# Gate logits inside the second gather, register tables in rows of 16, the experts' bias on VectorE and their rows added into the output

## The chip, the core and the metric

The kernel runs on one core of a Trainium2 chip. A core has TensorE (PE, with its weight loads listed as PEld), VectorE (DVE), ScalarE (ACT), GpSimd (POOL) and SyncE (SP), each with an instruction queue of its own that runs in order; they meet only through semaphores. Transfers are issued from SP's queue (direct) and from POOL's (indirect: one row of a table for each index). The metric is the device time in microseconds of one execution; a kernel is compared by the median of several.

## What is computed

The reference is four residual blocks over 3125 nodes of 256 features, with 50000 edges sorted by destination. Only the last two matter here:

```python
x = x + _L1_gnn_ref(_layernorm(x), edge_index, ...)   # GIN, two layers
x = x + _L1_ffn_ref(_layernorm(x)[None], ...)[0]      # mixture of 8 experts

# end of the GIN, after the rows of 512 are summed over the edges
h = relu(h @ W2a + b2a);  out = h @ W2b + b2b
# mixture
gate_logits = xf @ Wg + bg
top_w, top_i = top_k(gate_logits, 2);  top_w = softmax(top_w)
for e in range(8):
    h = gelu(xf @ W1[e] + b1[e])
    out = out + w_dense[:, e:e+1] * (h @ W2[e] + b2[e])
```

## The kernel before

Everything is one program of phases (`Phase`: a set of semaphores and a block; at its end all engines meet at a barrier and the semaphores are cleared). The nodes stand in 25 blocks of 128; `c.x` holds them on the chip throughout. The phases in order: `edges` (sorting tables), `spread_rows` (gather of the first layer), `reduce_net` (sums of the first layer, and its product), `route0` and `ffn0` (first mixture), `gather_gin1`, `gather_gin2`, `gate1`, `experts1`.

**`reduce_net`** runs 25 turns of R = 9 windows. SP loads the rows of a window with one direct transfer whose start it has in a register; VectorE marks which row belongs to which node (`mark`, three windows at once), TensorE sums (L815), VectorE adds the sum to the block it belongs to (`add`), whose number is in a register too. So each turn begins, on SP at L742 and on VectorE at L921, with a load of nine registers from a table in SBUF, `c.start[1]` or `c.blkno[1]`, at element `i * R`. VectorE's queue in a turn is written out by hand: three adds of the turn before, the register load, a mark, three adds, `finish` (the norm's reciprocal and shift, after ScalarE's root), a mark, three adds, the mark of the next turn, `measure` (adds the product to `c.x` and takes its statistics; its block number is one more register, loaded from `c.order[1]`).

**`gather_gin1` and `gather_gin2`** share `Gather`: 26 turns of 16 windows. POOL issues one indirect transfer a window (L1371) into 16 row buffers; before the first and the ninth window of a turn it waits for `ready`, which VectorE gives in `prepare` (L1391 copies eight columns of indices, L1394 marks eight windows). TensorE sums a window (L1383) into one of four PSUM banks, VectorE adds it to its block (L1403). `gather_sums` is VectorE's order in a turn: `prepare` of the first half, the second eight adds of the turn before, a load of 16 registers (L1575), `after`, `prepare` of the second half, the first eight adds. In `gather_gin2` TensorE has the product of a finished block between windows 4 and 9 (`network`), ScalarE the copy and the Relu for it, and VectorE's `after` adds the product to `c.x` (L1698), adds the bias row `bo` (L1700) and takes the statistics (L1703). At the end of the phase come the mean and variance of all 25 blocks (L968), one root on ScalarE (L963) and one reciprocal.

**`gate1`** normalizes the 25 blocks on VectorE (L1878) into `pay`, which SP stores to `dram.tok`; POOL copies each block (L1795), TensorE transposes it (L1809), ScalarE copies it out (L1850), TensorE multiplies it with the gate (L1816), VectorE adds the gate's bias (L1884). Then VectorE alone, but for two short products on TensorE, works out the top two, their weights and each token's place among 56 tiles of 128 (from L987 to L1946). SP's queue meanwhile copies `c.x` to `dram.acc`, loads the experts' first weights (`c.e1`, eight transfers of 1 MB), sends the second bias, split in three bf16 parts on ScalarE and VectorE, through DRAM into `c.eb`, and loads the first bias as columns (L1784).

**`experts1`** takes 56 tiles. POOL fetches the rows four tiles ahead; TensorE transposes them, makes the first product of a tile (L2023) and the second of the tile before (L2037), to which one short product with the bias parts adds the bias (L2040); ScalarE has the Gelu; VectorE copies the next weights (L2095) and scales the result by the token's weight (L2102); POOL adds the rows to `dram.acc` (L2129), each scatter after the one before has landed. Last, SP copies `dram.acc` to `out` (L1995).

Of the kernel before, what the change touches and what calls it, by code (L numbers as in the profile page):

```python
# [138 lines left out]
def edges(nc, sh, c, dram, src, dst, weight, x):  # L139
# [5 lines left out]
    with Phase(nc) as cx:  # L145
# [87 lines left out]
        def _(v):  # L233
# [7 lines left out]
            v.memset(pick[:, :], 0.0)  # L241
            after(v.memset(one[:, :], 1.0))
# [100 lines left out]
            def table(k):  # L343
# [5 lines left out]
                v.tensor_copy(c.blkno[k][:, :], psB[:, k, 0:m])  # L349
                v.tensor_copy(c.order[k][:, 2:], psB[:, k, m:m + NB])  # L350
                v.wait_ge(begun, k + 1)
                v.tensor_scalar(c.start[k][:, :], startf[:, k, 0:m], float(sh.E), None, ALU.min)
# [346 lines left out]
def reduce_net(nc, sh, c, dram, w0):  # L699
# [6 lines left out]
    with Phase(nc) as cx:  # L706
# [31 lines left out]
        def _(s):  # L738
            regs = [s.alloc_register(f"sp_r{j}") for j in range(R)]

            def turn(i):
                s.load(regs, c.start[1][0:1, bass.ds(i * R, R)])  # L742
                at = [s.snap(r, min_val=0, max_val=sh.E) for r in regs]
# [125 lines left out]
        def _(v):  # L869
            regs = [v.alloc_register(f"ve_r{j}") for j in range(R)]  # L870
# [25 lines left out]
            def measure(i):  # L896
                b = block_of(v, reg, i)
# [16 lines left out]
            def turn(i, last=False):  # L914
# [6 lines left out]
                v.load(regs, c.blkno[1][0:1, bass.ds(i * R, R)])  # L921
# [645 lines left out]
def gather_sums(v, m, regs, after=None, late=None):  # L1567


    def turn(i):  # L1570
# [7 lines left out]
        m.prepare(v, i, 1)  # L1578
        for j in range(m.H):
            m.add(v, regs, i, j)  # L1580
# [8 lines left out]
    with v.Fori(3, m.turns) as i:  # L1589
        turn(i)  # L1590
    for j in range(m.H, U):
        m.add(v, regs, m.turns - 1, j)
    if after:
        after(m.turns - 1)
        after(m.turns)


def gather_gin2(nc, sh, c, table, b2a, w2b, b2b):


    D, NB, H = sh.D, sh.NB, sh.HG
    HC = H // P
    with Phase(nc) as cx:
# [4 lines left out]
        w, bh, bo = sb("w", [P, HC, D], F32), sb("bh", [P, HC], F32), sb("bo", [P, D], F32)  # L1608
        hin, hT = sb("hin", [P, H], F32), sb("hT", [P, H], F32)
        psT, psO = ps("psT", [P, 512]), ps("psO", [P, 512])  # L1610
        names = ("w_in", "picked", "turned", "act", "down", "taken", "step")
        w_in, picked, turned, act, down, taken, step = (sem(n) for n in names)
        root = Root(cx, c, sh)
# [3 lines left out]
        def _(s):  # L1617
            with nc.allow_non_contiguous_dma(reason="a few hundred biases"):
                s.dma_start(w[:, :, :], w2b.rearrange("(k p) n -> p k n", p=P)).then_inc(w_in, 16)
                s.dma_start(bh[:, :], b2a.rearrange("(h p) -> p h", p=P)).then_inc(w_in, 16)  # L1620
                s.dma_start(bo[:, :], b2b.partition_broadcast(P)).then_inc(w_in, 16)
# [6 lines left out]
        def _(t):  # L1628
            t.sem_inc(act, 1)
            t.sem_inc(taken, 2)  # L1630

            def rows_in(i):
                if isinstance(i, int) and i == 2:
                    t.wait_ge(w_in, 48)
# [6 lines left out]
            def last(i, z):  # L1641
# [3 lines left out]
                for k in (2 * z, 2 * z + 1):  # L1645
                    ins = t.matmul(psO[:, 0:D], hT[:, k * P:(k + 1) * P], w[:, k, :], start=(k == 0), stop=(k == HC - 1))
# [584 lines left out]
```

## Time and profile before

| | us |
|---|---|
| median of three executions | 2828.72 (2827.46 to 2830.38) |
| the profiled execution, its own time | 2829.7 |
| its span, first to last instruction | 2827.9 |
| busy: PE / PEld | 2325.3 / 1540.2 |
| busy: DVE / ACT / POOL | 1297.1 / 799.0 / 1513.4 |

The span is smaller than the time of the same execution by 1.8 us, which lie before the first and behind the last instruction. Busy shares are means over phases with different limits, so they say little here; the phases have to be read one by one, from the timeline, from the waits and from the groups of instructions by line. In a timeline row stand the start, the duration, the engine, the line, the operation and tiles, the count of merged instructions and, in brackets, how long the engine had been idle and what released it.

### The profile page before, as it was taken

The numbers are of one execution on the slowest core, as the hardware profiler recorded it, in microseconds if no ns is written. First come the engines' busy times: TensorE is split into PE (matmuls) and PEld (weight loads), VectorE is DVE, ScalarE is ACT, GpSimd is POOL, SyncE is SP. The second block draws the span as 40 slices with busy tenths as digits, with TensorE's granted clock in tenths as the row PEclk, the third lists the DMA queues.
The fourth block names the chain that finished last, engine by engine and source line by source line (L and its number), as shares of the span: only waits on it lengthen the run. The fifth ranks groups of instructions, "written<-read, shape, count | busy, mean of one in ns | idle before, by whom it ended". The sixth has DMA issues, their size and how long they took to land. (4 is left out here: it accounts for less than half of the span.)

```text
span 2827.9 us, 51203 instructions
## 1 busy us (share of the span) xinstructions
PE 2325.3 (82%) x10461; PEld 1540.2 (54%) x10462; DVE 1297.1 (46%) x3598; ACT 799.0 (28%) x2273; POOL 1513.4 (54%) x1602
## 2 busy tenths in 40 slices
PE   4688777766888699688888887999999756999997
PEld 1244444435666588366666652333333245888886
DVE  6433333334666323444444434777777543222221
ACT  4655555550111256212222220000000011333332
POOL 1677777772111111477777765777777411444442
PEclk7666767778999799799999999999999957999998
DMA  2233333335777200343444355777777664222223
GB/s 58 57 100 100 99 100 102 104 95 180 207 217 214 63 12 19 112 117 116 120 116 120 116 100 166 208 208 208 208 208 209 142 214 131 36 35 34 33 35 70
DMA packets 221630, 338.39 MB, mean 120 GB/s; under 512 B 99738, under 2 KB 131310, under 8 KB 221510
## 3 DMA queue, kind: packets, MB, share of 16 engines
q0 software_dynamic: 83968, 229.76, 29.4%
q1 hardware_dynamic: 137346, 107.60, 13.3%
q10 hardware_dynamic: 260, 0.40, 0.1%
q8 instruction: 22, 0.36, 0.1%
q14 instruction: 34, 0.28, 0.0%
HBM read 261.27 MB, written 82.87 MB: 122 GB/s over the span
## 5 line engine op out<-in xcount | busy, mean ns | idle before, releaser
L1371 POOL DMA_INDIRECT g_grows<-table,g_idx x832 | 790.7, 950 | 319.7 <-issue 173.7
L1383 PE MATMUL g_psA<-g_grows,g_hot 128*128 128x256 f32 (+1 forms) x1664 | 704.6, 525 | 136.4 <-DMA g_grows<-table,g_idx 108.5
L1383 PEld LDWEIGHTS g_psA<-g_grows,g_hot 128*128 128x128 f32 x1664 | 273.9, 194 | 486.1 <-DVE agg L1403 201.5
L690 POOL DMA_INDIRECT spread_rows<-pay,placei x416 | 407.5, 980 | 139.9 <-issue 84.5
L1403 DVE TENSOR_TENSOR agg<-g_psA,agg 128x512 f32 x416 | 287.0, 690 | 126.9 <-PE g_psA L1383 81.3
L578 DVE TENSOR_SCALAR hot<-row,base,rec_w 128x128 bf16<-128x128 f32 x416 | 148.5, 357 | 323.0 <-DMA spread_rows<-pay,placei 304.5
L1403 DVE TENSOR_TENSOR xn<-g_psA,xn 128x256 f32 x416 | 176.1, 423 | 262.0 <-PE g_psA L1383 237.9
L620 PE MATMUL psG<-xs,hotT 128*128 x1248 | 262.4, 355 | 14.7 <-ACT pay L665 3.9
L815 PE MATMUL r_psA<-r_rows,r_hot 128*128 128x256 f32 x900 | 219.7, 389 | 66.5 <-DVE r_hot L883 60.2
L2129 POOL DMA_INDIRECT sums<-e_y,token_to x56 | 125.6, 2243 | 255.7 <-DVE e_y L2102 247.7
L665 ACT ACTIVATE pay<-psG,rec_w 128x256 f32<-128x256 f32 x416 | 195.3, 475 | 113.3 <-PE psG L620 94.0
L815 PEld LDWEIGHTS r_psA<-r_rows,r_hot 128*128 128x128 f32 x900 | 166.1, 192 | 108.8 <-issue 39.9
L2023 PE MATMUL e_psH<-e_xT,e_w 128*128 128x128 f32 x1792 | 216.1, 279 | 2.4 <-ACT e_xT L2064 2.4
L2037 PE MATMUL e_psY<-e,e_hT 128*128 x896 | 204.9, 382 | 7.7 <-DMA e<-in_L_ffn_W_dram 7.7
L2023 PEld LDWEIGHTS e_psH<-e_xT,e_w 128*128 128x128 f32 x1792 | 205.5, 193 | 9.5 <-ACT e_xT L2064 3.0
L2076 ACT ACTIVATE e_hT<-e_psH,eb 128x128 f32<-128x128 f32 x448 | 128.0, 369 | 288.5 <-PE e_psH L2023 288.5
L611 PE MATMUL psH<-identb,hot 128*128 128x128 bf16 x416 | 99.0, 258 | 117.5 <-DVE hot L578 103.2
L620 PEld LDWEIGHTS psG<-xs,hotT 128*128 128x128 bf16 x1248 | 130.0, 105 | 105.5 <-issue 83.5
L2037 PEld LDWEIGHTS e_psY<-e,e_hT 128*128 128x128 f32 x896 | 167.3, 192 | 28.8 <-issue 7.9
L2102 DVE TENSOR_SCALAR e_y<-e_psY,token_weight 128x256 f32<-128x256 f32 x56 | 27.1, 484 | 322.2 <-PE e_psY L2040 322.2
L611 PEld LDWEIGHTS psH<-identb,hot 128*128 128x128 bf16 x416 | 43.3, 109 | 185.4 <-DVE hot L578 136.7
L659 ACT COPY hotT<-psH 128x128 bf16<-128x128 bf16 x416 | 101.6, 268 | 121.4 <-PE psH L611 113.4
(333 smaller groups left out, 2765.8 us busy)
## 6 DMA issues: line engine op xcount, KB each, us to landing
r_rows<-spread_rows SPq DMA_DIRECT2D x225, 257.0 KB, 2.9
e<-in_L_ffn_W_dram SPq DMA_DIRECT2D x16, 1024.0 KB
g_grows<-table,g_idx POOLq DMA_INDIRECT x832, 3.6
rec_w<-records SPq DMA_DIRECT2D x416, 2.0 KB
spread_rows<-pay,placei POOLq DMA_INDIRECT x416, 2.5
table<-g_out SPq DMA_DIRECT2D x25, 256.0 KB
sums<-x SPq DMA_DIRECT2D x1, 3200.0 KB
tokens<-x_pay SPq DMA_DIRECT2D x5, 640.0 KB
```

The lines of the kernel that those rows point to most:

```text
L578: v.tensor_scalar(hot[:, j, :], c.row[:, :], c.base[0][:, w], c.rec[:, w, 1], ALU.add, ALU.is_equal).then_inc(hot_done, 1)
L611: t.transpose(psH[:, j % 2, 0:P], hot[:, j, :], c.identb[:, :]).then_inc(turned, 1)
L620: ins = t.matmul(psG[:, j % 2, 0:D], hotT[:, j, :], c.xs[:, bass.ds(blk, 1), q, :], start=(q == 0), stop=(q == 2))
L665: a.activation(pay[:, j, 0:D], psG[:, j % 2, 0:D], ACT.Copy, scale=c.rec[:, bass.ds(U * i + j, 1), 2]).then_inc(pay_done, 1)
L690: g.indirect_dma_start(dram.spread, bass.IndirectOffsetOnAxis(ap=place[:, j:j + 1], axis=0), pay[:, j, :], None, bounds_check=sh.E - 1, oo ...
L815: ins = t.matmul(psA[:, j % B, 0:D], hot[:, j, o, :], rows[:, j, o, 0:D], start=(o == 0), stop=(o == 1))
L1371: g.indirect_dma_start(m.rows[:, j, :], None, m.table, bass.IndirectOffsetOnAxis(ap=m.idx[:, j:j + 1], axis=0)).then_inc(m.row_in[j], 16)
L1383: t.matmul(m.psA[:, j % m.B, 0:m.F], m.hot[:, j, :], m.rows[:, j, :], start=True, stop=True).then_inc(m.summed, 1)
L1403: v.tensor_tensor(a, m.psA[:, j % m.B, 0:m.F], a, ALU.add).then_inc(m.added, 1)
L2023: ins = t.matmul(psH[:, q, f * P:(f + 1) * P], w1[:, j % 2, k, (4 * q + f) * P:(4 * q + f + 1) * P], xT[:, j % 2, k * P:(k + 1) * P], star ...
L2037: t.matmul(psY[:, j % 2, 0:D], hT[:, j % 2, f * P:(f + 1) * P], c.e2[:, bass.ds(e, 1), f, :], start=(f == 0), stop=False)
L2076: ins = a.activation(hT[:, j % 2, f * P:(f + 1) * P], psH[:, q, (f % 4) * P:(f % 4 + 1) * P], ACT.Gelu, bias=c.eb1[:, bass.ds(e, 1), f])
```

## The change

- **Gate inside the second gather.** In `gather_gin2` each block, once its product is added to `c.x`, also gets its norm and logits, one turn later: VectorE adds the aggregate of the statistics to `after`, and the reciprocal and the shift (`finish`) behind `prepare` of the second half; ScalarE has the root and the normalized block `pay`; SP stores it to `dram.tok`, 25 transfers of 128 KB; TensorE transposes it behind window 6 and multiplies it with the gate behind window 11; VectorE adds the gate's bias (`note`). The bias `bo` is now a product of one row on TensorE and no addition on VectorE. The norm, the stores, the copies and the logits leave `gate1`.
- **Register tables in rows of 16.** `c.start[1]` and `c.blkno[1]` hold nine entries in each row of 16, and SP and VectorE load 16 registers at `i * U`. The tenth entry of a row of `c.blkno[1]` is the block that `measure` needs, which loses its own load.
- **Expert bias on VectorE.** `c.eb` is the bias in f32 on all partitions (1 MB, one broadcast transfer). The short product leaves TensorE; VectorE adds the bias to the second product and then scales.
- **Expert rows into the output.** `gate1` copies `c.x` to `out` itself, and the experts' scatter adds into `out`, leaving out rows past the last node; `dram.acc` and the last copy go.

The tables, in `edges` and `reduce_net` (SP, then VectorE):

```diff
+            v.memset(c.start[1][:, :], 0)
+            v.memset(c.blkno[1][:, :], 0)
...
+                    rows = lambda tab: tab.rearrange("p (t u) -> p t u", u=U)
+                    blkno, start = (rows(tab[1][:, :])[:, :, 0:sh.R] for tab in (c.blkno, c.start))
+                    v.tensor_copy(rows(c.blkno[1][:, :])[:, 1:NB, sh.R], psB[:, 1, m:m + NB - 1])
...
-                s.load(regs, c.start[1][0:1, bass.ds(i * R, R)])
+                s.load(regs, c.start[1][0:1, bass.ds(i * U, U)])
...
-                b = block_of(v, reg, i)
+                if isinstance(i, int) and i == turns:
+                    b = block_of(v, reg, i)
+                else:
+                    b = bass.ds(v.snap(regs[R], min_val=0, max_val=NB - 1), 1)
...
-                v.load(regs, c.blkno[1][0:1, bass.ds(i * R, R)])
+                v.load(regs, c.blkno[1][0:1, bass.ds(i * U, U)])
```

`gather_sums`, and in `gather_gin2` what SP and TensorE get:

```diff
         m.prepare(v, i, 1)
+        if finish and not (isinstance(i, int) and i < 3):
+            finish(i - 1)
         for j in range(m.H):
             m.add(v, regs, i, j)
...
+            def store(i):
+                s.load([reg], c.order[0][0:1, bass.ds(i, 1)])
+                blk = s.snap(reg, min_val=0, max_val=NB - 1)
+                s.wait_ge(normed, i - 1)
+                s.dma_start(dram.tok[bass.ds(blk * P, P), :], pay[:, :]).then_inc(stored, 16)
...
+                    t.matmul(psO[:, 0:D], c.ones[0:1, :], bo[:, :], start=False, stop=True).then_inc(down, 1)
...
+            def turn_pay(i):
+                t.wait_ge(normed, i - 1)
+                t.wait_ge(noted, i - 1)
+                for k in range(KC):
+                    ins = t.transpose(psX[:, k * P:(k + 1) * P], pay[:, k * P:(k + 1) * P], c.ident[:, :])
+                ins.then_inc(payed, 1)
+
+            def score(i):
+                t.wait_ge(payT_done, i - 1)
+                for k in range(KC):
+                    ins = t.matmul(psX[:, D:D + X], payT[:, k * P:(k + 1) * P], wgt[:, k, :], start=(k == 0),
+                                   stop=(k == KC - 1))
+                ins.then_inc(scored, 1)
...
+                elif j == 6:
+                    turn_pay(i - 1)
+                elif j == 11:
+                    score(i - 1)
```

What ScalarE gets there (`network(i)` calls `root` and `norm` between the copy of `hin` and the Relu, `lift` behind the Relu):

```diff
+            def root(i):
+                a.wait_ge(mv_done, i - 1)
+                a.activation(sd[:, :], mv[:, 1:2], ACT.Sqrt, bias=c.eps[:, 0:1]).then_inc(sd_done, 1)
...
+                a.wait_ge(shifted, i - 1)
+                if not (isinstance(i, int) and i == 2):
+                    a.wait_ge(payed, i - 2)
+                    a.wait_ge(stored, 16 * i - 32)
+                a.activation(pay[:, :], flat(c.x[:, bass.ds(blk, 1), :]), ACT.Identity, bias=shift[:, 0:1],
+                             scale=rs[:, 0:1]).then_inc(normed, 1)
+
+            def lift(i):
+                a.wait_ge(payed, i - 1)
+                a.copy(payT[:, :], psX[:, 0:D]).then_inc(payT_done, 1)
```

And VectorE:

```diff
             def after(i):
+                if not (isinstance(i, int) and i == 2):
+                    note(i - 1)
                 v.load([reg], c.order[0][0:1, bass.ds(i, 1)])
...
-                v.tensor_tensor(x, x, bo[:, :], ALU.add).then_inc(step, 1)
-                v.wait_ge(step, i - 1)
                 tick(v, m.ticks)
-                v.bn_stats(flat(c.st[:, bass.ds(blk, 1), :]), x).then_inc(root.measured, 1)
...
+                v.bn_stats(st[:, :], x).then_inc(st_done, 1)
+                v.wait_ge(st_done, i - 1)
+                tick(v, m.ticks)
+                v.bn_aggr(mv[:, :], st[:, :]).then_inc(mv_done, 1)
+
+            def finish(i):
+                v.wait_ge(sd_done, i - 1)
+                v.reciprocal(rs[:, :], sd[:, :]).then_inc(rs_done, 1)
+                v.wait_ge(rs_done, i - 1)
+                v.scalar_tensor_tensor(shift[:, :], mv[:, 0:1], -1.0, rs[:, :], ALU.mult, ALU.mult).then_inc(shifted, 1)
+
+            def note(i):
+                v.load([own], c.order[0][0:1, bass.ds(i, 1)])
+                blk = v.snap(own, min_val=0, max_val=NB - 1)
+                v.wait_ge(scored, i - 1)
+                v.tensor_tensor(flat(c.lg[:, bass.ds(blk, 1), :]), psX[:, D:D + X], bgt[:, :], ALU.add).then_inc(noted, 1)
```

SP in `gate1`, then TensorE, VectorE and POOL in `experts1`:

```diff
-            s.dma_start(dram.acc[0:NB * P, :].rearrange("(b p) d -> p b d", p=P), c.x[:, :, :]).then_inc(stored, 16)
+            s.dma_start(out[0:(NB - 1) * P, :].rearrange("(b p) d -> p b d", p=P), c.x[:, 0:NB - 1, :]).then_inc(stored, 16)
+            s.dma_start(out[(NB - 1) * P:sh.N, :], c.x[0:sh.LAST, NB - 1, :]).then_inc(stored, 16)
             for e in range(X):
                 s.dma_start(c.e1[:, e, :, :], ew1[e, :, :].rearrange("(k p) n -> p k n", p=P)).then_inc(e_in, 16)
+            s.dma_start(c.eb[:, :], eb2.rearrange("e n -> (e n)").partition_broadcast(P)).then_inc(b_in, 16)
+            s.wait_ge(b_in, 16)
...
-                b = c.eb[:, bass.ds(e * D, D)]
-                t.matmul(psY[:, j % 2, 0:D], c.onesb[0:3, :], b, start=False, stop=True).then_inc(down, 1)
...
+                v.load([own], c.tile_expert[0:1, bass.ds(n + 1, 1)])
+                e = v.snap(own, min_val=0, max_val=X - 1)
+                v.wait_ge(down, n + 1)
+                tick(v, ticks)
+                v.tensor_tensor(yb[:, j % 2, :], psY[:, j % 2, 0:D], c.eb[:, bass.ds(e * D, D)], ALU.add).then_inc(biased, 1)
...
-                g.indirect_dma_start(dram.acc, bass.IndirectOffsetOnAxis(ap=c.tok_to[:, n:n + 1], axis=0), y[:, n % 2, :],
+                g.indirect_dma_start(out, bass.IndirectOffsetOnAxis(ap=c.tok_to[:, n:n + 1], axis=0), y[:, n % 2, :],
+                                     None, bounds_check=sh.N - 1, oob_is_err=False, compute_op=ALU.add).then_inc(sent[n % 2], 16)
```

## Rows read from the trace of the kernel before

**Rows 1.** One line's instructions, for four register loads: ns min/median/max, first and last start.

```profile
L742 SPq TENSOR_LOAD <-start x25: 742/1866/1888, 650.3 to 914.7; - x25
...
L921 DVEq TENSOR_LOAD <-blkno x25: 853/2072/2093, 657.4 to 926.0; - x25
...
L1575 DVEq TENSOR_LOAD <-blkno x52: 1096/1100/1131, 1159.3 to 2221.7; - x52
...
L1694 DVEq TENSOR_LOAD <-order x25: 304/308/319, 1779.4 to 2249.4; - x25
```

**Rows 2.** Timeline of `reduce_net`, VectorE's marks and the first sums behind one.

```profile
756.35 0.96 DVE L883 TENSOR_TENSOR r_hot<-r_psK,r_krel 128x768 f32<-128x768 f32 x1 [1.34 <-POOL r_krel L767]
...
818.12 0.96 DVE L883 TENSOR_TENSOR r_hot<-r_psK,r_krel 128x768 f32<-128x768 f32 x1 [1.96 <-PE r_psA L815]
...
819.21 1.13 PE L815 MATMUL r_psA<-r_rows,r_hot 128*128 128x256 f32 x4 [1.66 <-DVE r_hot L883]
```

**Rows 3.** Timeline of `gather_gin2`: first turn, then the last turn's middle.

```profile
1712.21 1.22 DVE L1394 TENSOR_TENSOR g_hot<-g_psK,krel 128x1024 f32<-128x1024 f32 x1
...
1714.27 0.94 POOL L1371 DMA_INDIRECT g_grows<-table,g_idx  x1 [32.24 <-SPq L1603]
...
2221.62 0.69 DVE L1403 TENSOR_TENSOR agg<-g_psA,agg 128x512 f32 x1 [0.71 <-PE g_psA L1383]
...
2223.50 0.42 DVE L1698 TENSOR_TENSOR x<-g_psO,x 128x256 f32 x1 [1.18 <-issue]
...
2225.05 1.22 DVE L1394 TENSOR_TENSOR g_hot<-g_psK,krel 128x1024 f32<-128x1024 f32 x1
...
2227.71 0.95 POOL L1371 DMA_INDIRECT g_grows<-table,g_idx  x1 [0.30 <-issue]
```

**Rows 4.** Groups by line: count, busy us, mean ns, idle before and its releasers.

```profile
L1383 PE MATMUL g_psA<-g_grows,g_hot 128*128 128x256 f32 (+1 forms) x1664 | 704.6, 525 | 136.4 <-DMA g_grows<-table,g_idx 108.5
...
L1700 DVE TENSOR_TENSOR x<-x,g_bo 128x256 f32 x25 | 10.8, 431 | 0.9
...
L906 DVE BATCH_NORM_AGGREGATE r_mv<-r_st 128x2 f32<-128x6 f32 x25 | 4.5, 182 | 3.8 <-DVE r_st L903 3.5
...
L910 DVE RECIPROCAL r_rs<-r_sd 128x1 f32<-128x1 f32 x25 | 4.1, 163 | 33.5 <-ACT r_sd L857 33.5
```

**Rows 5.** Timeline of the end of `gather_gin2` and of `gate1`.

```profile
2256.66 1.76 DVE L968 BATCH_NORM_AGGREGATE mv_x<-st_x 128x2 f32<-128x6 f32 x25
...
2258.46 0.32 ACT L963 ACTIVATE sd<-mv_x,eps 128x25 f32<-128x25 f32 x1 [7.36 <-DVE mv_x L968]
...
2259.99 0.37 SPq L1764 DMA_DIRECT2D wg<-in_L_ffn_Wg_dram  x1
...
2306.18 5.09 SPq L1784 DMA_DIRECT2D eb<-in_L_ffn_b_dram  x8
...
2310.82 0.67 PE L1809 MATMUL x_psT<-ident,x_in 128*128 128x128 f32 x2
...
2313.01 0.17 DVE L1884 TENSOR_TENSOR x_lg<-x_psG,bg 128x8 f32<-128x8 f32 x1 [1.72 <-PE x_psG L1816]
...
2356.21 0.22 DVE L1946 TENSOR_TENSOR token_to<-x_owner,x_tno 128x56 int32<-128x56 f32 x1
```

**Rows 6.** Stretch of 6 us in `gate1`: engines' busy time, granted clock, DMA share, GB/s.

```profile
2288.00:2294.00 6.00, 5.78 (x27) 4.89 (x25) 0.67 (x4) 1.50 (x5) 1.61 (x4) 0.50 1.02 416
```

**Rows 7.** `experts1`: two timeline rows of TensorE, and the group of the bias loads.

```profile
2406.94 0.28 PE L2040 MATMUL e_psY<-eb,onesb 3*128 x1
2407.15 3.84 PE L2023 MATMUL e_psH<-e_xT,e_w 128*128 128x128 f32 x32
...
L2040 PEld LDWEIGHTS e_psY<-eb,onesb 3*128 3x128 bf16 x56 | 5.1, 91 | 18.6 <-issue 18.6
```

**Rows 8.** The end: timeline of SP's queue, and the waits of that queue.

```profile
2815.13 0.63 SPq L1995 DMA_DIRECT2D out_dram<-sums  x1
...
SPq L1956 <- DMA out_dram<-sums: 11.3, 1, 11.3
```

More of the change, by code:

```diff
@@ L1564, in _, with gather_sums @@
             gather_sums(v, m, regs, late=late)
-def gather_sums(v, m, regs, after=None, late=None):
+def gather_sums(v, m, regs, after=None, late=None, finish=None):
     def turn(i):
@@ L1588, in gather_sums @@
     turn(2)
-    with v.Fori(3, m.turns) as i:
+    turn(3)
+    with v.Fori(4, m.turns) as i:
         turn(i)
@@ L1593, in gather_sums, with gather_gin2 @@
     if after:
[L1594 to L1602, printed above, removed]
+        for i in (m.turns - 1, m.turns):
+            after(i)
+            finish(i)
+def gather_gin2(nc, sh, c, dram, table, b2a, w2b, b2b, wg, bg):
+    D, NB, H, X = sh.D, sh.NB, sh.HG, sh.X
+    HC, KC = H // P, D // P
     with Phase(nc) as cx:
@@ L1681, in network @@
                 ins.then_inc(act, 1)
+                if not (isinstance(i, int) and i == 2):
+                    lift(i - 1)
             network(2)
-            with a.Fori(3, NB + 2) as i:
+            network(3)
+            with a.Fori(4, NB + 2) as i:
                 network(i)
-            root.scalar(a)
+            root(NB + 1)
+            norm(NB + 1)
+            lift(NB + 1)
         @block.vector
@@ L1690, in _ @@
             regs = [v.alloc_register(f"ve_g2_{j}") for j in range(U)]
-            reg = v.alloc_register("ve_g2")
+            reg, own = v.alloc_register("ve_g2"), v.alloc_register("ve_g2b")
             def after(i):
+                if not (isinstance(i, int) and i == 2):
+                    note(i - 1)
                 v.load([reg], c.order[0][0:1, bass.ds(i, 1)])
@@ L1875, in _ @@
             after(v.tensor_scalar(valid[:, :], num[:, :], float(sh.N), None, ALU.is_le))
-            with v.Fori(0, NB) as b:
-                w = bass.ds(b, 1)
-                v.tensor_scalar(flat(pay[:, w, :]), flat(c.x[:, w, :]), c.mv[:, w, 0], c.rs[:, w],
-                                ALU.subtract, ALU.mult).then_inc(norm, 1)
-            v.wait_ge(w_in, 32)
-            def logits(b, j):
-                v.wait_ge(lg_done, b + 3)
-                v.tensor_tensor(flat(lg[:, bass.ds(b, 1), :]), psG[:, j, 0:X], bgt[:, :], ALU.add).then_inc(added, 1)
-            pairs(v, NB, logits)
-            v.wait_ge(added, NB + 2)
-            top_two(v, after, lg[:, :, :], [h[:, :, :] for h in hot], key[:, :, :], tmp[:, :, :], best[:, :, :],
+            top_two(v, after, c.lg[:, :, :], [h[:, :, :] for h in hot], key[:, :, :], tmp[:, :, :], best[:, :, :],
                     down[:, :, :], cop[:, :, :])
```

178 lines of the change are left out of this document (64 added, 114 removed).

## The prediction

> **What bounds the kernel now.** The chain of waits that ended last is cut off at the last scatter, so I read the kernel phase by phase: first the register loads and the timeline of `reduce_net`, then the timeline of `gather_gin2`, then that of its end and of `gate1`, then `experts1` and the last copy. Four different things set the pace.
>
> In `reduce_net` it is VectorE's hand-written queue. The loads of nine registers at L921 start 657.4 to 926.0, 25 of them, so a turn is 268.6 / 24 = 11.19 us. Before the mark behind such a load VectorE stood 1.96 us, and TensorE waited 1.66 us for that mark [rows 1, 2]: TensorE alone would need 11.19 - 1.66 = 9.53 us. The releaser named at that mark is a sum, but the idle time is the register load, 2.07 us in the median [rows 1].
>
> In `gather_gin2` it is POOL. From its first issue to the ninth of the last turn, 408 issues later, is 513.44 us [rows 3], 1.258 us each and 20.13 us a turn; back to back an issue costs 0.95 + 0.30 = 1.25. TensorE, VectorE and ScalarE follow that pace with little to spare.
>
> `gate1` is serial: from SP's first transfer (2259.99) to the last logits (2313.18) it is the norm and a ring of copies, transposes and products at half clock (granted 0.50, that is 1.2 GHz), and from there to 2356.43 VectorE alone [rows 5, 6]. `experts1` is set by TensorE without gaps; the last copy stands alone, 2815.13 to the end of the span [rows 8].
>
> **Register tables.** The same table of integers read 16 at a time costs VectorE 1.10 us (L1575), nine at a time 2.07, or 0.86 in every fourth turn, where the nine begin at a multiple of four entries [rows 1]. SP's load falls from 1.87 as well, and `measure` loses its load of 0.3. On the path stands VectorE's: 0.97 us a turn, 24 x 0.97 = 23.3 us if the whole queue moves up. It may not: in the turn of row 756.35 VectorE's load was a short one, and the next turn's mark then waited 1.34 us for POOL's keys, that is for SP's rows [rows 2]. SP's load was long there and will not be now, but some of this stays. I take 20 us; bounds 0 (all of it comes back as that wait) and 24. Filling the tables costs two memsets while `edges` waits for its first input, and a copy of 24 entries: nothing I can count.
>
> A rule stands against this. The Trainium skill (Runtime: NRT & Kernel Launch, section Instruction fetch mechanics) says that a register load costs some 200 ns for each register, in bulk too. By it 16 would cost more than nine; it is the last rival below. The nine at L742 fit it (1866 / 9 = 207 ns), the 16 at L1575 do not (1100 / 16 = 69 ns), and that row is the very form that comes in [rows 1].
>
> **Gate inside the gather, per turn.** VectorE first, because POOL's ninth issue of a turn waits for its second mark. In row order today: the add to `c.x` at 2223.50, the bias, the statistics, the mark at 2225.05: 1.55 us [rows 3]. The bias goes (0.43), the aggregate comes (0.18, and a wait of 3.8 / 25 = 0.15 before it) [rows 4], and in front comes `note`: a register load (0.31) and an addition of eight columns (0.17) [rows 1, 5], partly beside each other. The mark comes 0.2 to 0.4 us later. There is room: it ended 2226.27 and POOL's issue came 2227.71, 1.44 later, where the first one came 0.84 behind its mark (1713.43 to 1714.27) [rows 3], so some 0.6 us are free. `finish` (twice 0.16 and a gap) stands behind the mark and delays eight adds by 0.36; in the second half VectorE waits for TensorE again, 0.71 us at the last add alone, where 0.2 is the usual gap [rows 3]. ScalarE's root is done while VectorE marks (1.22 us), so `finish` should find it. TensorE gets some 1.5 us a turn (the old ring of two transposes and four small matmuls took 2.36 us at half clock with a copy inside it [rows 5]; the bias product as that at L2040, 0.28 [rows 7], up to double in f32), and has 136.4 / 52 = 2.6 us of idle time a turn [rows 4]. Its two new waits stand at windows 6 and 11, and what they wait for is due well before (the other side's rival, below); behind them queue the windows, and behind these the adds, the marks and POOL. SP's queue is otherwise empty in this phase; 128 KB more in 20 us are small beside 16 windows of 256 KB. I take 2 us for 24 turns, bounds 0 and 12 (0.5 us a turn, the far end of what does not fit 0.6).
>
> ScalarE now has Sqrt, Identity and Relu in one turn. The trace shows Relu and then Sqrt with no table load between them: the root at 2258.46 follows the last Relu after 7.36 us of nothing [rows 5]. So no load is priced.
>
> **The end of the gather.** The last block's gate has no cover. The 25 aggregates (1.76) and the root (0.32) over all blocks go, but the last Relu waits behind the norm of the block before, and behind the last product come the aggregate, root, `finish`, norm, transposes, copy, product and addition. From the transposes on the nearest rows are the old gate's last block, 2310.82 to 2313.18, 2.36 us [rows 5]; with the rest I estimate 5 us more, bounds 2 and 8.
>
> **What is left of `gate1`.** VectorE: about 1.6 us of a start, casts and memsets (an estimate: ten small ones of 0.17 [rows 5]), then 2313.18 to 2356.43, 43.25 us: 44.9. Beside it SP must bring 3.2 MB out, 8.4 MB of weights and 1 MB of bias, and then the bias columns. At the 416 GB/s of [rows 6] 12.7 MB take 30.5 us, then 5.09 of issue [rows 5] and some 2 to land: 38. By the old phase, which had sent 15 MB when it came to the columns at 2306.18, it is 46.2 x 12.7 / 15.1 + 7 = 46. A near tie; I take 45.5 where 96.4 stood (2259.99 to 2356.43): 50.9 us gained, bounds 48 and 53.
>
> **Experts.** The bias product holds TensorE for 0.21 us (2406.94 to 2407.15); the weight loader stood 18.6 / 56 = 0.33 us before it and loaded for 0.09 [rows 7]. So 0.21 to 0.42 a tile, 56 tiles: 12 to 23.5 us. I take 0.30, 16.8 us, nearer the row of the product itself. VectorE's addition is hidden, since it waits for TensorE most of each tile; at the very end it costs 0.5.
>
> **The last copy.** SP's wait of 11.3 and its issue of 0.63 go [rows 8]: 11.9 us, with no other side, as nothing follows.
>
> **Sum.** -20 + 2 + 5 - 50.9 - 16.8 + 0.5 - 11.9 = -92.1, and 2829.7 - 92.1 = 2737.6 for an execution like the profiled one. That one is 1.0 above the median of the three shown, so the median would be 2736.6; since more of my terms are bounded by zero gain than by more gain, I say 2738.
>
> **Rivals**, each as a change of that sum.
>
> *Rows are late* (chance 0.12): `reduce_net` keeps its turn because SP's transfers take the place of the register load. For it: row 756.35. Against: SP's own load shrinks with it. 2738 + 16 = 2754 if a fifth of the 20 us is left.
>
> *The gather gets longer* (0.14): VectorE's second mark or TensorE's extra 1.5 us passes the 0.6 free, and each turn is 0.5 to 1 us longer: 2738 + 12 to 22, some 2754. For it: both margins are thin. Against: POOL's constant 0.30 gap.
>
> *Transfers bound the rest of `gate1`* (0.10): the bias broadcast and the columns end after VectorE, 5 us later: 2743.
>
> *The other side: the gate's chain stops TensorE's queue* (0.03). At window 6 TensorE stands for `normed`. If the norm is not there, windows, adds and POOL stand too, and every turn pays the way from the last add through root, `finish` and norm to the transposes. The point is 92 / 24 = 3.8 us a turn: above it the change is slower than before. The serial way of 2.36 from the transposes plus about 2 for root, `finish` and norm would be 4.4, 24 x 4.4 = 105: 2829.7 - 94 + 105 = 2841. Against: the second mark ends 3.96 us behind the last add (2222.31 to 2226.27 [rows 3]) and `finish` and the norm need some 1.3 more, while six windows at 1.25 are 7.5.
>
> *A load of 16 costs by the register* (0.03): at 207 ns each 3.3 us, 1.2 more than now where a gain of 0.97 is in the sum, so 25 x 1.2 + 20 = 50 more: 2788, still faster. Against: L1575.
>
> The forecast has the remaining 0.58. **Range**: 2724 to 2758. The low end is the forecast with 0.42 a tile, 24 in `reduce_net` and the gather at no cost; the high end takes in the first two rivals one at a time, and leaves out both together, the last two, and a little at the low end. A difference of 0.2% (5.7 us) is about what can be told from no change: faster by more 0.96, within it 0.01, slower 0.03, the last from the rival of the other side alone.
>
> **What would show it.** Right: L921 at 1.1 us and turns of 10.2 to 10.5 in `reduce_net`; POOL's 0.30 gaps unbroken in `gather_gin2` and 20.1 to 20.3 a turn; some 45 us between the last logits and the first load of the experts' second weights; tiles shorter by 0.2 to 0.4 us; the last scatter the last work. Wrong: marks that wait for POOL's keys in every turn, POOL released by `g_hot` with more than 0.3 us, TensorE idle at the transposes of `pay`, SP's landing last in `gate1`, or tiles as long as before.

## The result and the profile after

The changed kernel takes 2792.63 us (2787.24 to 2795.58, 4 runs) where the kernel before took 2829.14: a ratio of 0.9865, 95% interval 0.985 to 0.9881. It is faster, as forecast, but by 36.5 us and not by 91, and the time lies above the range. The profiled execution has a span of 2785.2 us, 42.7 less than before; the account below is made from the two spans. That execution is the fastest of the four, 5.4 us under their median, so the terms below hold to some microseconds only.

| stretch, in both traces | before | after | difference | forecast |
|---|---|---|---|---|
| `reduce_net`, first to last mark | 295.8 | 274.8 | -21.0 | -20 |
| `gather_gin2`, first issue to the ninth of the last turn | 513.44 | 570.95 | **+57.5** | **+2** |
| from there to SP's first transfer of `gate1` | 32.28 | 35.58 | +3.3 | +5 |
| from there to the first load of the experts' second weights | 97.24 | 45.79 | -51.5 | -50.9 |
| from there to the first scatter | 36.05 | 36.96 | +0.9 | 0 |
| first to last scatter, 55 tiles | 418.06 | 394.56 | -23.5 | -16.8 |
| last scatter to the end of the span | 16.56 | 9.97 | -6.6 | -11.4 |
| all else | | | -1.9 | 0 |

One row holds the miss. The lines that answer to [rows 1, 2], one line's loads and VectorE's marks in the timeline of the changed kernel:

```profile
L751 SPq TENSOR_LOAD <-start x25: 968/975/994, 647.3 to 891.1; - x25
L933 DVEq TENSOR_LOAD <-blkno x25: 1096/1104/1126, 654.2 to 901.5; - x25
...
763.39 0.96 DVE L892 TENSOR_TENSOR r_hot<-r_psK,r_krel 128x768 f32<-128x768 f32 x1
...
769.98 0.96 DVE L892 TENSOR_TENSOR r_hot<-r_psK,r_krel 128x768 f32<-128x768 f32 x1 [1.01 <-PE r_psA L824]
773.62 0.96 DVE L892 TENSOR_TENSOR r_hot<-r_psK,r_krel 128x768 f32<-128x768 f32 x1
```

The load fell from 2.07 to 1.10 us and a turn from 11.19 to 10.30 in the mean (654.2 to 901.5 in 24 turns; the turn shown, 763.39 to 773.62, is 10.23). The view puts the 1.01 us before the second mark down to a sum; as before, it is the register load, now the one of 1.10 us.

To read the gather, take two turns. First VectorE's row order between the last add of one turn and the first of the next, in a turn of 20.78 us (timeline of the changed kernel; start, duration, and in brackets the idle time and its releaser):

```profile
1840.91 0.69 DVE L1415 TENSOR_TENSOR agg<-g_psA,agg 128x512 f32 x1 [0.21 <-DVE agg L1415]
1842.77 0.17 DVE L1801 TENSOR_TENSOR logits<-g_psX,g_bg 128x8 f32 x1 [1.17 <-issue]
1843.42 0.42 DVE L1783 TENSOR_TENSOR x<-g_psO,x 128x256 f32 x1 [0.48 <-issue]
1844.00 0.43 DVE L1786 BATCH_NORM_STATS2 g_st<-x 128x6 f32 x1 [0.15 <-DVE x L1783]
1844.56 0.18 DVE L1789 BATCH_NORM_AGGREGATE g_mv<-g_st 128x2 f32<-128x6 f32 x1
...
1844.81 1.22 DVE L1406 TENSOR_TENSOR g_hot<-g_psK,krel 128x1024 f32<-128x1024 f32 x1
1845.95 0.15 DVE L1793 RECIPROCAL g_rs<-g_sd 128x1 f32<-128x1 f32 x1
1846.14 0.16 DVE L1795 SCALAR_TENSOR_TENSOR g_shift<-g_mv,g_rs 128x1 f32<-128x1 f32 x1
1846.43 0.69 DVE L1415 TENSOR_TENSOR agg<-g_psA,agg 128x512 f32 x1
```

and the ends of the same piece in the kernel before:

```profile
1999.85 0.69 DVE L1403 TENSOR_TENSOR agg<-g_psA,agg 128x512 f32 x1 [0.75 <-PE g_psA L1383]
...
2004.37 0.68 DVE L1403 TENSOR_TENSOR agg<-g_psA,agg 128x512 f32 x1
```

From 1840.91 to 1846.43 are 5.52 us; the same piece took 4.52 before (1999.85 to 2004.37). So VectorE's queue got 1.00 us longer: 0.65 for `note` (1842.77 to 1843.42), 0.48 for `finish`, and 0.13 less for the rest, where the aggregate took the place of the bias. The other parts of its turn are 14 steps of 0.902 from add to add (the two half turns of eight) and 1.89 around the first mark: 12.63 + 1.89 + 5.52 = 20.04 us of its own, where 12.63 + 1.81 + 4.52 = 18.96 stood in a turn of 20.13.

Then a turn of 23.87 us, the commonest kind. POOL's ninth issue, TensorE at window 4, VectorE's adds behind it:

```profile
2053.81 0.94 POOL L1383 DMA_INDIRECT g_grows<-table,g_idx  x1 [3.47 <-DVE g_hot L1406]
2054.15 2.08 PE L1395 MATMUL g_psA<-g_grows,g_hot 128*128 128x512 f32 x2 [3.15 <-DVE agg L1415]
...
2058.93 0.69 DVE L1415 TENSOR_TENSOR agg<-g_psA,agg 128x512 f32 x1 [1.23 <-PE g_psA L1395]
2060.64 0.69 DVE L1415 TENSOR_TENSOR agg<-g_psA,agg 128x512 f32 x1 [1.01 <-PE g_psA L1395]
```

and the stretches of that turn (length; busy time of PE, PEld, DVE, ACT and POOL; then the granted clock, the DMA engines' busy share and GB/s):

```profile
2046.00:2050.00 4.00, 4.00 (x11) 1.73 (x10) 2.24 (x4) 0.62 (x1) 3.08 (x4) 1.00 0.77 213
2050.00:2052.00 2.00, 1.00 (x3) 0.17 (x1) 1.32 (x5) 0.25 (x1) 0.34 (x1) 1.00 0.74 203
2052.00:2054.00 2.00, 0.00 (x0) 0.00 (x0) 1.83 (x4) 0.50 (x2) 0.19 (x1) 0.89 0.15 59
2054.00:2056.00 2.00, 1.85 (x2) 0.73 (x3) 1.48 (x3) 0.15 (x1) 1.70 (x2) 0.50 0.37 94
2056.00:2058.00 2.00, 2.00 (x7) 1.46 (x6) 1.38 (x2) 0.88 (x4) 1.39 (x3) 0.50 0.72 219
2058.00:2060.00 2.00, 2.00 (x3) 0.63 (x3) 0.69 (x1) 0.26 (x1) 1.45 (x2) 0.50 0.72 195
2060.00:2062.00 2.00, 2.00 (x7) 1.00 (x6) 0.96 (x2) 0.37 (x1) 1.63 (x2) 0.90 0.73 217
```

TensorE has four banks to sum into, so at window 4 it stands idle until VectorE makes its first add. It stood 3.15 us; the granted clock fell from 1.00 to 0.50 (2.4 to 1.2 GHz) and stayed there for some 6 us of full work. The window behind the stand then took 2.08 us for its two records, where 1.12 is usual. VectorE waits for these slow sums, its second mark comes later still, POOL stands 3.47 us for the mark, the rows of windows 8 to 15 come late, and TensorE runs back to back to the next stand. Over the phase the granted clock was 0.91, before 0.99 (stretches of the kernel before, then of the changed one):

```profile
1714.00:2237.00 523.00, 471.12 (x1103) 177.53 (x1104) 368.26 (x579) 42.25 (x120) 396.25 (x416) 0.99 0.73 207
...
1691.00:2280.00 589.00, 508.56 (x1304) 237.32 (x1304) 381.20 (x652) 71.32 (x189) 393.35 (x416) 0.91 0.67 191
```

Groups of waits (sum, times, longest), two of the changed kernel and the last of them in the kernel before:

```profile
POOL g_grows L1383 <- DVE g_hot L1406: 136.8, 46, 35.3
...
PE g_psA L1395 <- DVE agg L1415: 68.1, 24, 3.2
...
PE g_psA L1383 <- DVE agg L1403: 12.1, 29, 0.7
```

Of POOL's 136.8 us, 69.8 are the starts of the two gathers (34.5 and 35.3) and 60.0 are 21 waits for the second mark in the second gather, 1.1 to 3.5 us each in the timeline of POOL.

The rest, in the timeline of `gate1` and of the end (the rows that answer to [rows 5, 7, 8]):

```profile
2296.78 0.17 DVE L1801 TENSOR_TENSOR logits<-g_psX,g_bg 128x8 f32 x1 [3.10 <-PE g_psX L1694]
2297.92 0.39 SPq L1851 DMA_DIRECT2D out_dram<-x  x1
...
2334.80 6.06 SPq L1859 DMA_DIRECT2D eb<-in_L_ffn_b_dram  x8
...
2340.42 0.22 DVE L1959 TENSOR_TENSOR token_to<-x_owner,x_tno 128x56 int32<-128x56 f32 x1
2343.71 19.55 SPq L2006 DMA_DIRECT2D e<-in_L_ffn_W_dram  x8
...
2501.53 3.76 PEld L2033 LDWEIGHTS e_psH<-e_xT,e_w 128*128 128x128 f32 x32
2501.74 3.73 PE L2033 MATMUL e_psH<-e_xT,e_w 128*128 128x128 f32 x32
...
2775.23 1.55 POOL L2143 DMA_INDIRECT out_dram<-e_y,token_to  x1 [2.01 <-DMA out_dram<-e_y,token_to]
```

46.9 us lie between the last logits and the second weights, where some 45 were forecast. Here SP's bias columns, not VectorE, end the phase: the second weights start 3.1 us behind the end of `token_to`, where VectorE ended the phase before they started 0.8 behind it, so SP's landing costs some 2 us.

### The profile page after: what moved, and what is told of

Same layout as the page of the kernel before. It is cut to its first block and busy times, and to the rows that moved or that the text cites. A ratio compares the mean times of both kernels' runs of the same rounds, so it can differ in the third digit from the quotient of the medians.

```text
span 2785.2 us, 51405 instructions
## 1 busy us (share of the span) xinstructions
PE 2296.0 (82%) x10455; PEld 1571.4 (56%) x10456; DVE 1304.4 (47%) x3654; ACT 817.9 (29%) x2320; POOL 1488.7 (53%) x1577
## 5 line engine op out<-in xcount | busy, mean ns | idle before, releaser
L1395 PEld LDWEIGHTS g_psA<-g_grows,g_hot 128*128 128x128 f32 x1664 | 299.6, 204 | 434.8 <-issue 180.9
L2143 POOL DMA_INDIRECT out_dram<-e_y,token_to x56 | 118.0, 2107 | 240.9 <-DVE e_y L2116 238.9
L2112 DVE TENSOR_TENSOR e_yb<-e_psY,eb 128x256 f32<-128x256 f32 x56 | 23.8, 424 | 265.5 <-PE e_psY L2047 265.5
```

The lines of the kernel that those rows point to most:

```text
L1395: t.matmul(m.psA[:, j % m.B, 0:m.F], m.hot[:, j, :], m.rows[:, j, :], start=True, stop=True).then_inc(m.summed, 1)
```

## Experiments

Three theories stood for the gather: the late mark in front of POOL, VectorE's whole queue, and TensorE's clock; the rival to all of them was that TensorE's own new products (about 1.6 us a turn) overfill it. Each run's gather is the stretch of the table, 408 issues, in its profiled execution: 513.44 before, 570.95 after. Each ratio is to the kernel before as it ran beside that run: a median of 2829.0 us for the first four runs, 2829.2 for the three parts, the bias back, VectorE's two additions and the product done twice, and 2833.1 for the other four.

**Mark first.** `gather_sums` makes the second mark before the work on the finished block:

```diff
+        m.prepare(v, i, 1)
         if after and not (isinstance(i, int) and i < 3):
             after(i - 1)
-        m.prepare(v, i, 1)
```

> VectorE's second mark is made before the work on the finished block, which then stands between the mark and the first adds; the same work for every engine. If what lengthens the gather is that POOL waits for a late mark, POOL's issues close up, a turn is 20.1 us again and the time is about 2740. If it is VectorE's whole queue (20.05 us of its own in a turn, and its waits for TensorE on top), a turn is 20.5 to 20.8 us, 2750 to 2757. If it is TensorE's clock, which falls because TensorE stands before window 4 while VectorE does all this in one piece, the piece is as long as before, the clock still falls to 0.50 in most turns, and the time is 2775 to 2793.

2738.55 us, ratio 0.9681 (0.9664 to 0.9697); gather 518.38. POOL is hardly held any more. But the time from the end of a first mark to the issue that waits for it falls from 4.4 us over ten turns to its least, 0.82, and from then on turns are 20.2 us with a few of 20.6 and 21.3: VectorE's queue, 19.5 us of its own now and two waits of 0.58 and 0.57 for TensorE, is just too long. TensorE still stands 2.56 us in the steady turns. In most of them its clock stays at 1.00; in three, the turns of 21.2 to 21.4, it fell to 0.50 for a while (0.92 over the turn).

**Mark first and the work spread** between the first adds:

```diff
-        if after and not (isinstance(i, int) and i < 3):
-            after(i - 1)
         m.prepare(v, i, 1)
-        if finish and not (isinstance(i, int) and i < 3):
-            finish(i - 1)
         for j in range(m.H):
             m.add(v, regs, i, j)
+            if after and not (isinstance(i, int) and i < 3):
+                if j == 1:
+                    after(i - 1)
+                elif j == 2:
+                    finish(i - 1)
```

> As the run before, and the work on the finished block is spread between the first adds (after the second add the add to x, the statistics and the note, after the third the reciprocal and the shift), so that VectorE never leaves TensorE without a free bank for long. Same work in sum. Clock and mark together: TensorE stands under 2 us at window 4, its clock stays at 1.00, turns are 20.1 to 20.4 us, time 2740 to 2748. VectorE's whole queue: still 20.8, 2757. TensorE's own extra work of some 1.6 us a turn as the cause: nothing changes, 2785 to 2795.

2728.53 us, ratio 0.9646 (0.963 to 0.9662). Every turn is 20.0 us (one is 20.1), the gather takes 510.20, and no stand of TensorE for an add is longer than 0.9 us. The granted clock is 0.99 again:

```profile
1690.00:2219.00 529.00, 494.99 (x1302) 205.91 (x1302) 379.03 (x652) 66.38 (x189) 393.34 (x416) 0.99 0.75 213
```

The same work, in another order, costs the gather nothing: ScalarE's part and SP's 25 stores are in it too. TensorE's products as a cause by themselves fall with this run.

**Filler on TensorE.** The changed kernel with useless products in TensorE's stand:

```diff
                     m.window(t, i, j)
+                    if not (isinstance(i, int) and i < 3) and j == 3:
+                        t.wait_ge(act, i - 1)
+                        for _ in range(5):
+                            t.matmul(psT[:, 0:240], c.ident[:, :], w[:, 0, 0:240], start=True, stop=True)
```

> The changed kernel with five more f32 products of 128 x 240 (some 0.4 us each at full clock, 2 us a turn) on TensorE between window 3 and window 4, where it stands; nobody reads them. Clock: TensorE no longer stands long enough to lose its clock, the turns of 23 to 24 us become turns of about 20.8 like the best of the changed kernel, and the time falls by 40 to 50 us to 2742 to 2755, with more work. TensorE's own extra work as the cause: 2 us a turn more, about 2835. The mark or VectorE's queue without the clock: no change, 2790.

2744.97 us, ratio 0.9702 (0.9686 to 0.9718): 47.7 us faster than the changed kernel, with more work. Timeline of TensorE around the filler (L1716):

```profile
2053.53 1.12 PE L1395 MATMUL g_psA<-g_grows,g_hot 128*128 128x512 f32 x2 [0.22 <-DMA g_grows<-table,g_idx]
2054.50 2.19 PE L1716 MATMUL g_psT<-g_w,ident 128*128 128x240 f32 x10
2057.01 1.12 PE L1395 MATMUL g_psA<-g_grows,g_hot 128*128 128x512 f32 x2 [0.33 <-DVE agg L1415]
```

No stand of more than 0.94 us in the steady turns, no half clock (0.99 over the phase), and turns 5 to 24 are all 20.77 to 20.83 us. This splits the 57.5 us: the gather takes 528.07 with the clock held, so 42.9 us are the clock's and 14.6 VectorE's queue and mark. The split compares two single executions, the slowest of this run's four (2750.5) and the fastest of the changed kernel's; their spans differ by 36.8 us, since the end of the gather is 3.4 longer here and other stretches some 3. The 20.8 can be closed too: VectorE's own 20.04, and two waits for TensorE of some 0.58 and 0.57, where 0.21 is there anyway, behind the products of windows 9 and 11: 20.04 + 0.37 + 0.36 = 20.77. The waits are measured, so this is an account of the turn and no forecast of it.

**The note on ScalarE**, with the gate's bias as a product of one row on TensorE:

```diff
...
-                ins.then_inc(scored, 1)
...
+                t.matmul(psX[:, D:D + X], c.ones[0:1, :], bgt[0:1, :], start=False, stop=True).then_inc(scored, 1)
...
+                a.copy(flat(c.lg[:, bass.ds(blk, 1), :]), psX[:, D:D + X]).then_inc(noted, 1)
```

> The note (register load and addition of the gate's bias, 0.64 us of VectorE's queue in the turn of 1836 to 1857) moves off VectorE: the gate's bias is one more short product on TensorE (about 0.2 us) and ScalarE copies the logits out. VectorE's queue: its own work in a turn falls from 20.05 to 19.4 us, with its waits 20.1 to 20.2, and the time is 2738 to 2746. Clock: TensorE stands 0.6 us less at window 4, so the clock holds too, same number. TensorE's own work as the cause: slower by 5, about 2797.

2748.24 us, ratio 0.9708 (0.9692 to 0.9725); gather 541.03. Between the theories: TensorE still stands 2.2 to 2.5 us, the clock still falls to 0.50 in two of three turns (as from 2058 to 2060 and from 2102 to 2104), and two turns of 22.05 to 22.25 us follow each of 20.55. Also the turns at full clock are longer than the 20.1 to 20.2 I expected: VectorE's own part is 19.4 as reckoned, but its waits for sums come to 1.1 us, the longest of them behind TensorE's new product of one row. Relief for VectorE is not enough as long as the stand remains.

**Three of the four parts.** The kernel before with the tables, the expert bias and the output scatter, and the gate where it was:

> The kernel before with the register tables, the expert bias on VectorE and the rows added into the output, but with the gate's norm and logits where they were, behind the second gather. By the trace of the changed kernel: 21 us in reduce_net, 23.5 in the tiles, some 6 at the end, 2829 - 50 = 2779, and second-gather turns of 20.1 us. By the forecast's own terms (20, 16.8 - 0.5, 11.9): 2781. The rival that the gather's 57 us come from the tables or the later copies and not from the gate: turns of 22 to 24 us, 2830.

2773.38 us, ratio 0.9801 (0.9785 to 0.9818); gather 512.35. So the gate's move as written made the kernel 19.3 us slower (2792.63 - 2773.38), and in the order of the second run 44.9 us faster (2728.53 - 2773.38), which is near what the forecast had for it: 50.9 - 2 - 5 = 43.9. That the two agree so well is in part luck: in this run `gate1` up to the second weights is 92.77 already and not 97.24, so 4.5 of the 50.9 come without the gate's move, and the gather is 2 us shorter in the spread order where 2 longer were forecast.

**The GIN's bias back on VectorE**, in the spread order (the product of one row leaves TensorE, an addition of 0.42 us comes back to `after`):

> The kernel with the mark first and the work spread, but the GIN's bias added on VectorE again (some 0.6 us a turn with its wait) and no product of one row on TensorE (0.6 us a turn less there). VectorE's whole queue as the limit: its own work rises from about 20.05 to 20.65 us a turn, 25 turns of at least 20.6, 2728.5 + 13 = 2742 or more, with the clock falling again perhaps. TensorE as the limit: 2728 or less. POOL alone as the limit: 2728 to 2730.

2726.70 us (2725.09 to 2728.57), ratio 0.964 (0.9624 to 0.9656); gather 509.89, turns of 20.0. My expectation for VectorE's queue was wrong here: the 20.65 us that I reckoned for it fit into turns of 20.0, so a sum of pieces measured in one order is no bound for another order. That the small pieces and register loads, spread out, fall into time that VectorE spends between adds anyway is my reading and not shown by a run; POOL's issues alone set the pace.

**The mirror.** Is VectorE's part enough, or TensorE's, without anything else of the change? Three runs on the kernel before, with work that nobody reads: first two additions on VectorE ahead of the second mark.

```diff
                 v.bn_stats(flat(c.st[:, bass.ds(blk, 1), :]), x).then_inc(root.measured, 1)
+                v.tensor_tensor(idle[:, 0, :], x, bo[:, :], ALU.add)
+                v.tensor_tensor(idle[:, 1, :], x, bo[:, :], ALU.add)
```

> The kernel before with two more additions of 128 x 256 on VectorE (0.43 us each and their gaps, together about as much as the change adds to VectorE's queue in a turn) ahead of the second mark of the second gather, read by nobody; TensorE, ScalarE and SP as before. VectorE's queue and mark, and behind them TensorE's clock: turns of 20.8 us or, where the clock falls, of 22 to 24, and 15 to 60 us more, 2844 to 2890. If TensorE's new products are needed for the fall: turns of at most 20.8 and 1.00 on the clock, 2829 to 2845. If neither the queue nor the mark is near its limit: 2829.

2831.84 us, ratio 1.0006 (0.9996 to 1.0015); gather 514.44. I expected too much: the mark's end now lies 1.16 us ahead of the ninth issue in most turns and 0.83 in the others, where it lay 1.76 and 1.43, so 0.60 us were eaten, and 0.6 was what the forecast called free. The least that POOL needs is 0.81.

Then TensorE's new products with constant operands, alone and together with the two additions:

```diff
                     ins.then_inc(down, 1)
+                    t.matmul(psX[:, 0:D], c.ones[0:1, :], bo[0:1, :], start=True, stop=True)
...
+                elif j == 6:
+                    for k in range(2):
+                        t.transpose(psX[:, k * P:(k + 1) * P], w[:, k, 0:P], c.ident[:, :])
+                elif j == 11:
+                    for k in range(2):
+                        t.matmul(psX[:, D:D + 8], w[:, k, 0:P], w[:, k, 0:8], start=(k == 0), stop=(k == 1))
```

> The kernel before with the changed kernel's new products on TensorE in the second gather, made from constant operands and read by nobody: two transposes behind window 6, the product of one row behind window 9, two products of eight columns behind window 11; VectorE, ScalarE and SP as before. A chain around the turn (POOL's ninth issue, eight issues, landing, TensorE's windows 8 to 15 with the products among them, VectorE's last adds and its block, the mark, the next ninth issue) had 0.6 to 0.95 us free; these products put 1.0 us on it: turns of 20.1 to 20.4, the clock mostly at 1.00, 2829 to 2836. If TensorE's new products alone are the cause: turns of 22 to 24 and 2860 to 2890.

> The run before and the two idle additions on VectorE together, each of them nearly harmless alone. The chain around the turn: 1.0 + 0.6 us on 0.6 to 0.95 free, so the mark comes late by some 0.7, turns of 20.8 us at least, and where TensorE then stands long enough at window 4 its clock falls and the turn goes to 22 to 24: 2845 to 2890. If the two do not add up (each on its own engine): under 2840. If the cause is something else in the change (the waits between ScalarE, VectorE and TensorE, or SP's stores): 2829 to 2838.

Alone: 2829.89 us, ratio 0.999 (0.9981 to 1.0); gather 511.23, the mark some 0.7 us nearer to the issue and still early enough. Together: 2840.34 us, ratio 1.0028 (1.0018 to 1.0038); gather 526.95. The mark is late in every turn from the fourth on, most turns are 20.44 us, and in turns 6 to 8 the clock fell and they took 22.0 to 23.5. POOL's ninth issue in one of the steady turns:

```profile
2078.16 0.94 POOL L1371 DMA_INDIRECT g_grows<-table,g_idx  x1 [0.75 <-DVE g_hot L1394]
```

Alone the two parts bring the mark 0.6 and 0.7 us nearer; of 1.76 - 0.81 = 0.95 together they are 0.35 too much, and a turn is longer by about that. So each half fits the room, both together do not, and the waits between the engines that the change also brings are not needed for the late mark. The size is below the 20.8 I expected; the two additions are 0.6 us where the change brings 1.00. The lasting loss of the clock is not in this run: TensorE stands 1.5 to 1.8 us in the steady turns, and its clock stays at 1.00. VectorE's full 1.00 without TensorE's products was not run.

**The bias product of a tile, done twice:**

```diff
                 b = c.eb[:, bass.ds(e * D, D)]
+                t.matmul(psY[:, j % 2, 0:D], c.onesb[0:3, :], b, start=False, stop=False)
```

> The kernel before with the short bias product of each tile done twice (the bias is added twice). If such a product with its weight load costs 0.42 us of TensorE's time in the steady tiles, 55 tiles are 23 us longer, 2852; at the 0.21 us of the timeline's start to start, 11.7 us, 2841; at the 0.30 of the forecast 2845.

2835.76 us, ratio 1.0022 (1.0012 to 1.0031): 0.10 us a tile (7.71 from scatter to scatter, 7.60 before), less than all my figures. Timeline of TensorE with the doubled product:

```profile
2500.71 0.09 PEld L2040 LDWEIGHTS e_psY<-eb,onesb 3*128 3x128 bf16 x1 [0.33 <-issue]
2500.72 0.28 PE L2040 MATMUL e_psY<-eb,onesb 3*128 x1
2500.73 0.09 PEld L2041 LDWEIGHTS e_psY<-eb,onesb 3*128 3x128 bf16 x1
2500.83 0.27 PE L2041 MATMUL e_psY<-eb,onesb 3*128 x1
2501.03 3.65 PEld L2023 LDWEIGHTS e_psH<-e_xT,e_w 128*128 128x128 f32 x32 [0.21 <-issue]
2501.03 3.84 PE L2023 MATMUL e_psH<-e_xT,e_w 128*128 128x128 f32 x32
```

The second product streams behind the first. What the first one costs lies around it: the weight loader stands 0.33 us before it, and behind it the next weights are not ahead any more. They start with their product at 2501.03, while in the changed kernel they start 0.21 earlier (2501.53 and 2501.74 above). From the last product of one tile to the first of the next are 0.52 us in the kernel before and 0.22 in the changed one, and the second product there follows the first by 0.21 us and 0.11: 0.30 + 0.10 = 0.40 of the 0.42 to 0.43 that a tile gained.

**No last copy** in the kernel before:

> The kernel before without its last copy from the sums to the output (the output is not written). The forecast's term: the copy's issue and its wait, 11.9 us, 2817. By the changed kernel's trace, where 10 us lie between the last scatter's issue and the end: 6 us of the end are not the copy's but come behind the last landing anyhow, and about 3 to 6 us go, 2823 to 2826.

2827.57 us, ratio 0.998 (0.997 to 0.9989), 5.5 us less; 10.8 us from the last scatter's issue to the end of the span, near the changed kernel's 9.97. So the copy was worth some 6 us. What else lies there is in POOL's instructions at the phase's closing line (from left: duration in ns three times, then the start), in the kernel before, in this run and in the changed kernel:

```profile
L1956 POOLq DRAIN  x1: 6262/6262/6262, 2815.2 to 2815.2; - x1
...
L1956 POOLq DRAIN  x1: 6262/6262/6262, 2814.7 to 2814.7; - x1
...
L1969 POOLq DRAIN  x1: 6261/6261/6261, 2778.2 to 2778.2; - x1
```

Once the last scatter has landed, a drain of POOL's queue takes 6.26 us ahead of the closing barrier, in all three. Before, it ran beside the copy (2815.2 to 2821.4, while SP waited to 2827.0); without the copy it is what ends last.

**Columns first.** In the version with the bias back, SP issues the experts' first bias ahead of everything in `gate1`:

> The kernel with the mark first, the work spread and the GIN's bias on VectorE, and in gate1 SP issues the experts' first bias (the columns) ahead of everything else and no longer behind the broadcast of the second. If SP's landing closes gate1 (token_to ended 3.1 us before the experts' first weight load in the changed kernel, 0.8 in the one before): some 2 us less, about 2724.5. If VectorE closes it: no change, 2727.

2728.16 us (2726.24 to 2728.57), ratio 0.9629 (0.9613 to 0.9646): by the times no difference that can be told, as the kernel before was itself 3.9 us slower beside this run. The trace tells more: `token_to` now ends 0.7 us before the second weights, so VectorE closes `gate1`, and from SP's first transfer to the second weights are 43.48 us, where the other five runs with the gate inside the gather and the changed kernel have 45.4 to 46.1. In the version it started from (45.41) the gap was only 1.1 and not 3.1: VectorE ended `gate1` 1.6 us later there, so which of SP and VectorE closes it changes between these runs.

## Why the prediction was right or wrong

*Register tables: right.* 20 forecast, 21.0 measured; the marks' wait for POOL's keys, which could have taken it back, fell from 13.7 us in 9 waits to 5.3 in 5. The rule of the Trainium skill that stood against it (Runtime: NRT & Kernel Launch, section Instruction fetch mechanics: some 200 ns a register) is not borne out by this trace: 16 registers in 1.10 us are 69 ns each.

*Gate inside the gather, per turn: the step that failed.* "I take 2 us for 24 turns, bounds 0 and 12" became 57.5. Three parts of its working went wrong. First, VectorE was counted up to its mark (0.2 to 0.4 us) and 0.36 behind it was put down as harmless; measured is 0.52 up to the mark and 1.00 in its queue, with 1.17 of room in a turn. Second, TensorE's 1.5 us (0.38 + 0.69 + 0.51 = 1.58 in the trace) were set against a mean idle time of 2.6 us a turn. That mean holds the first gather and the waits for each gather's first rows (21.1 and 9.9 us); in the second gather's steady turns TensorE was idle 1.7 us. And the idle time stood where rows were late; the products went where VectorE waits for the next sum, and used the same room as VectorE's own addition: the mirror shows TensorE's part alone and 0.6 us on VectorE alone to be free and both together not. These two are the rival *The gather gets longer*, and its price of 12 to 22 us holds: 14.6. Third, nothing in the sum or the rivals had the clock, and it was worth 42.9 us of the 57.5. The forecast listed "POOL released by `g_hot` with more than 0.3 us" as the sign against it, and that is what the trace shows. The other side's rival named a wait at window 6 that is not there: outside the last two blocks TensorE does not stand for `normed`.

*The end of the gather and `gate1`: right.* +3.3 and -51.5 for +5 and -50.9; in the runs with the clock held the end of the gather is +5.7 to +6.7, still in its bounds. The near tie of SP and VectorE was one, and SP's landing came last by some 2 us, which the forecast had as a rival of 5.

*Experts: right in mechanism, the term too small.* 0.42 a tile, 23.5 us: the upper bound, which was the loader's row [rows 7], and not the product's own row that I leaned to.

*The last copy: too large.* 11.9 was taken with no other side because nothing follows, but POOL's drain of 6.26 us ran beside the copy and takes its place at the end: 5.5 us came of leaving out the copy alone, 6.6 in the changed kernel. Why the drain takes so long is open.

In the spread order the kernel takes 2728.5 us for a forecast of 2738: the tiles give 6.7 more and the gather 5.2 more (2 + 3.2) than the sum had, the copy 4.8 less, which is 7.1 of the 9.5 us.

## What to carry to other kernels

In a ring of engines that wait for each other, count each engine's whole queue for a turn and add its waits at the places where they stand, for the order in which the work will run; a mean idle time says nothing about room, and work on two engines that is free on each alone can cost time on both together. When an engine's work comes in one piece, ask which other engine it leaves without work and for how long: here moving 2.5 us of small operations behind the mark was worth 54 us against the order as written, and spreading them between adds another 10. And before calling an idle gap of TensorE harmless, read the granted clock behind it.

## What was not expected of the hardware

TensorE lost half its granted clock inside a phase in which it was busy 86% of the time (508.6 of 589 us), after stands of 2.4 to 3.2 us at one place of the turn, and of 2.2 to 2.5 us with the note on ScalarE. The length of the stand alone does not tell: one of 3.16 us (up to 1805.62) left the clock at 1.00, one of 2.43 us (up to 1867.95) was followed by 0.65 over the next 4 us, and with the mark first only three of sixteen stands of 2.55 to 2.58 us brought a fall. Stands of 1.5 to 1.8 us, in the mirror, brought none. What decides is open. Five products of no use in that stand, 2.19 us a turn, made the kernel 47.7 us faster. A drain of POOL's queue of 6.26 us at the end of the last phase was not expected either.
